# Order of TensorE's steps: during a gated attention the other stream goes first whenever its next step should be ready

## The edit

`choose_order` now keeps for each stream whether its last step was a gated unit. Among the streams that should be ready, one whose last step was a gated unit comes after one whose last step was not; the time of the last step decides only between equals. Steps, costs and delays stay as they are.

```diff
--- before.py
+++ after.py
@@ -149,11 +149,13 @@
 
 def choose_order(streams):
 
+
     order, now, ready, last = [], 0.0, [HEAD_START * s for s in range(STREAMS)], [0.0] * STREAMS
+    gated = [False] * STREAMS
     running = list(range(STREAMS))
     while running:
         at = [s for s in running if ready[s] <= now]
-        s = min(at, key=lambda s: last[s]) if at else min(running, key=lambda s: ready[s])
+        s = min(at, key=lambda s: (gated[s], last[s])) if at else min(running, key=lambda s: ready[s])
         begin = max(now, ready[s])
         step = next(streams[s], None)
         if step is None:
@@ -161,7 +163,7 @@
             continue
         name, cost, delay = step
         now = begin + cost
-        last[s], ready[s] = now, now + delay
+        last[s], ready[s], gated[s] = now, now + delay, name == "gated unit"
         order.append((s, name))
     return order
```

## What the kernel has to compute

```python
x = x + _L0_xattn_ref(_layernorm(x), ctx, ctx, ...)     # causal attention
x = x + _L0_ffn_ref(_layernorm(x), ...)                 # mixture, 2 of 8 experts
x = x + _L1_xattn_ref(_layernorm(x), ctx, ctx, ...)
x = x + _L1_ffn_ref(_layernorm(x), ...)
x = x + _L2_xattn_ref(_layernorm(x), ctx, ...)          # self attention, attention over ctx, ffn
x = x + _L2_ffn_ref(_layernorm(x), ...)                 # the gated attention
x = x + _L3_xattn_ref(_layernorm(x), ctx, ctx, ...)     # rotated, window of 64
x = x + _L3_ffn_ref(_layernorm(x), ...)

def _L2_ffn_ref(x, ...):
    ...
    expert_mask = (jax.nn.one_hot(ti, NE, dtype=probs.dtype) * tp[..., None]).sum(-2)
    gates = jnp.moveaxis(expert_mask, -1, 0)
    def expert_step(acc, params):
        ...
        scores = jnp.einsum('bhqd,bhkd->bhqk', q, k) * scale
        p = jax.nn.softmax(scores, axis=-1)
        o = jnp.einsum('bhqk,bhkd->bhqd', p, v)
        o = o.transpose(0, 2, 1, 3).reshape(B, S, E) @ ow.T + ob_
        return (acc + o * g[..., None], None)
```

## Where the time went without the edit

| | before |
|---|---|
| median of three runs | 3449.07 us (3444.51 to 3456.27) |
| profiled execution, own time | 3452.55 us |
| profiled execution, span | 3450.7 us, mean granted clock 0.925 |
| TensorE matmul busy (PE) | 2847.6 us, 83% |
| TensorE weight load (PEld) | 2076.5 us, 60% |
| VectorE (DVE) | 1969.7 us, 57% |
| ScalarE (ACT) | 1446.4 us, 42% |
| GpSimd (POOL) | 635.8 us, 18% |

### Its profile

One profiled execution on the slowest core, in us unless ns is written; L12 is line 12 of the kernel. 1 busy time (PEld: TensorE's weight loads), 2 busy tenths in 40 slices (PEclk: granted clock), 3 DMA queues, 4 the chain that ended last, 5 costly groups with the idle time before them and its releaser, 6 DMA issues.

```text
span 3450.7 us, 63998 instructions
## 1 busy us (share of the span) xinstructions
PE 2847.6 (83%) x24306; PEld 2076.5 (60%) x24306; DVE 1969.7 (57%) x6642; ACT 1446.4 (42%) x3218; POOL 635.8 (18%) x853
## 2 busy tenths in 40 slices
PE   5888888866786998988988988988988988987953
PEld 2344666634574875765765755755755755756842
DVE  2566444456544456656656666666666666655432
ACT  1344434333474854434434434334434434435621
POOL 0122112222312011111111111111111111111043
PEclk8898999977898999999999999999999999999987
DMA  7300646400373710000000000000000000003464
GB/s 253 113 23 22 189 139 196 142 21 21 122 226 101 230 34 8 2 9 7 3 9 7 3 9 7 3 9 8 3 9 7 3 9 4 3 4 107 136 185 130
DMA packets 146511, 217.08 MB, mean 63 GB/s; under 512 B 20376, under 2 KB 99232, under 8 KB 146080
## 3 DMA queue, kind: packets, MB, share of 16 engines
q1 hardware_dynamic: 133920, 187.80, 17.9%
q0 software_dynamic: 12288, 25.19, 2.4%
HBM read 159.83 MB, written 53.08 MB: 62 GB/s over the span
## 4 chain that ended last, share of the span: by engine, by line
PE 56%; DVE 18%; ACT 13%; issue 5%; DMA 3%; SPq 2%; another core or an unknown queue 2%; POOL 1%; DVEq 0%; POOLq 0%; ACTq 0%
ACT ex L1130 5%; PE bank L594 5%; PE bank L443 5%; PE bank L610 5%; PE bank L381 4%; DVE mx L1594 4%; PE bank L387 4%; PE bank L536 4%; PE bank L463 3%; PE bank L544 3%; PE bank L447 3%; PE bank L453 3%; PE bank L372 2%; DMA expert<-in_moe 2%; PE bank L426 2%
## 5 line engine op out<-in xcount | busy, mean ns | idle before, releaser
L1130 ACT ACTIVATE ex<-bank 128x512 f32<-128x512 f32 x896 | 486.3, 600 | 644.2 <-PE bank L453 434.8
L1594 DVE TENSOR_REDUCE mx<-bank 128x4 bf16<-128x512 f32 x640 | 408.3, 684 | 103.9 <-PE bank L432 58.4
L943 POOL TENSOR_TENSOR rstd<-vare,power 128x2 f32<-128x2 f32 x192 | 136.0, 708 | 1454.4 <-DVE vare L1387 1454.4
L536 PE MATMUL bank<-qm,expert 128*128 128x128 f32 x1872 | 259.0, 282 | 32.7 <-DMA expert<-in_moe 26.8
L1009 POOL TENSOR_TENSOR oT<-oT 128x128 f32<-128x128 f32 x256 | 118.9, 465 | 833.2 <-DVE oT L1710 833.2
L610 PE MATMUL bank<-ev,ex 128*128 128x65 f32 x2048 | 266.2, 273 | 0.4 <-ACT ex L1130 0.4
L536 PEld LDWEIGHTS bank<-qm,expert 128*128 128x128 f32 x1872 | 233.4, 195 | 50.4 <-DMA expert<-in_moe 39.3
L952 POOL DMA_INDIRECT sent<-tail_tok,pos x192 | 191.1, 995 | 392.7 <-DVE pos L1522 348.8
L610 PEld LDWEIGHTS bank<-ev,ex 128*128 128x128 f32 x2048 | 257.3, 192 | 8.4 <-DVE mx L1594 2.1
L426 PE MATMUL bank<-km,qb 32*128 32x512 bf16 x640 | 135.8, 431 | 134.6 <-DVE mx L1594 40.6
L381 PE MATMUL bank<-hT,wproj 128*128 128x256 f32 x736 | 228.9, 406 | 17.0 <-ACT hT L1093 8.3
(11 more groups left out here) (208 smaller groups left out, 5216.5 us busy)
## 6 DMA issues: line engine op xcount, KB each, us to landing
expert<-in_moe SPq DMA_DIRECT2D x78, 578.0 KB
expert<-in_moe SPq DMA_DIRECT2D x78, 512.0 KB
expert<-in_moe SPq DMA_DIRECT2D x78, 384.0 KB
sent<-zeros SPq DMA_DIRECT2D x8, 2560.0 KB, 9.1
ex<-sent SPq DMA_DIRECT2D x234, 64.0 KB
answered<-qm SPq DMA_DIRECT2D x234, 64.0 KB
ctxT<-ctx_kept SPq DMA_DIRECT2D x32, 128.0 KB
wproj<-in_wproj SPq DMA_DIRECT2D x1, 3328.0 KB
```

Of the source, the lines that this page charges most:

```text
L536: mm = nc.tensor.matmul(ps[:, chunk(c)], expert[s][:, t % SLOTS, chunk(c)], t_turned[s][:, t % 2, :], start=True, stop=True)
L1130: give(nc.scalar.activation(ex[s][:, i], ps[:].rearrange("p (i q) -> p i q", i=4), ACT.Exp, scale=SCALE), *key)
L1594: give(nc.vector.tensor_reduce(mx[s][:, b, HB * i:HB * i + HB], ps[:].rearrange("p (i k) -> p i k", i=HB), AX.X, ALU.max), *k, "s", b, i)
```

## Forecast, written ahead of the run

TensorE was taken as full in gated stretches, with idle time to cover elsewhere. Per period, 1.0 us for three steps and about 0.3 us for the clock, over seven periods an estimated 9 us: 3440 us, range 3415 to 3461.

## Measured

New time over old: 1.0279, so slower.

The changed kernel took 3548.97 us (median of 8 runs, 3539.55 to 3556.22) against 3453.33 us before (8 runs): a ratio of 1.0279, 95% interval 1.0262 to 1.0295. The prediction was 3440 us with a range up to 3461 us.

What follows compares the result with a forecast made beforehand.

Steps and rivals of the forecast that it cites:

- three more steps of the other stream: Per period of about 256 us: steps leaving the uncovered stretch to run under gated units, 1.0 us won for three.
- collisions elsewhere: Outside the places counted: a shifted order also changes collisions there; the prediction gave no size, saying it can't price them.
- the sum: Per period: 1.0 us for three covered steps and about 0.3 us for the clock; over seven periods an estimated 9 us.
- The count of three: Gated stretches, per period: one weighing place in the first, score pair and weighing in the second; three gated units spared.
- a delay of zero: First pair of score matmuls and first weighing of an attention: the new order differs only after such a step.
- 0.34 us a step: Uncovered 116 us stretch: about 60 steps with some 20 us of TensorE idle, so 0.34 us each.
- The clock was put at 0.3 us won a period: TensorE's clock, 0.94 and 0.93 in the stretches without gated units: about 0.3 us won per period.
- The risk that was named: Three places a period: back-to-back score steps expose two 684 ns VectorE reductions each; 29 us lost, 3469 us; slower chance 0.21.

## Afterwards

### Why the prediction was wrong

The prediction said that the new rule spares three gated units in a period of 256 us, that three more steps of the other stream come under their cover, and that this wins 9 us (3440 us). It left collisions elsewhere out of the sum, as it could not price them. As the strongest way to a slower end it named score steps issued back to back that fill the shared banks and wait for VectorE (3469 us). The kernel became 96 us slower (ratio 1.0279).

**The cause.** Most of the loss, 71 to 78 of the 96 us, comes from where the two streams meet in the stretch behind stream 0's gated attention, in which neither stream has gated units. The rule brings stream 1 two steps further during stream 0's gated attention, and from there on the fixed order pairs other steps with each other. With the order before, and only the stretch from stream 0's gated attention to stream 1's taken from the changed kernel, the kernel took 3565.71 us against 3453.28; with only that stretch put back in the changed kernel it took 3472.86 us instead of 3548.97. The first of these is more than the whole change; its cut leaves four steps of stream 1 in a row, which is a likely reason. Adding the parts one after another to the kernel before gives:

| turns taken from the changed kernel | ratio to before | this part adds |
|---|---|---|
| stream 0's gated attentions | 0.9977 | -8 us |
| and the first half of the stretch behind them | 1.0044 | +23 us |
| and its second half | 1.0183 | +48 us |
| and stream 1's gated attentions (the whole change) | 1.0279 | +33 us |

Each part is a difference of two ratios, and by their intervals it is uncertain by some 6 to 9 us.

**The second half, +48 us.** There stream 1's two feed-forward steps no longer alternate with steps of stream 0; they follow each other, and stream 0's turn and projection (a transpose of its normed rows and the product behind it) follow in a block too. Each result is needed by the next step of its own stream, and nothing stands between. TensorE's matmuls in that stretch of the changed kernel, in order of time (start us, us, instruction, idle before and what ended it):

```profile
2409.66 0.59 PE L743 MATMUL bank<-hT,wf 128*128 128x256 f32 x2
2411.27 2.02 PE L752 MATMUL bank<-wf,hid 128*128 128x128 f32 x16 [1.02 <-ACT hid L1307]
2413.13 1.03 PE L374 MATMUL bank<-masks,identb 128*128 128x512 bf16 x4
2415.00 0.44 PE L377 MATMUL bank<-ident,h_tok 128*128 128x128 f32 x2 [0.84 <-DVE h_tok L1395]
...
2419.05 0.39 PE L428 MATMUL bank<-km,qb 32*128 32x512 bf16 x2 [1.57 <-DVE km L1438]
...
2422.18 0.61 PE L428 MATMUL bank<-km,qb 32*128 32x512 bf16 x2 [1.79 <-DVE mx L1596]
```

The four waits shown are 5.2 us in 13 us. In the same half the kernel before waited nowhere for `hid` or `km`, and less for `mx` (total us, times, longest):

```profile
PE bank L426 <- DVE mx L1594: 0.9, 1, 0.9
```

Busy time and clock of the changed kernel from there (columns: PE, PEld, DVE, ACT, POOL, granted clock, DMA share, GB/s):

```profile
2412.00:2416.00 4.00, 2.96 (x21) 1.91 (x19) 2.68 (x12) 0.38 (x1) 0.72 (x1) 1.00 0.00 0
2416.00:2420.00 4.00, 2.43 (x16) 1.77 (x15) 2.41 (x8) 2.50 (x7) 0.00 (x0) 1.00 0.00 0
2420.00:2424.00 4.00, 1.96 (x7) 0.55 (x7) 3.15 (x11) 0.00 (x0) 2.01 (x3) 0.52 0.00 2
2424.00:2428.00 4.00, 3.12 (x9) 1.06 (x10) 3.76 (x15) 0.22 (x1) 1.65 (x2) 0.50 0.18 49
```

TensorE was busy for 2.96 and 2.43 of 4 us, and then the clock stood at 0.50, that is 1.2 of 2.4 GHz. The kernel before enters the same place busy for 4.00 and 3.64 of 4 us. Its clock falls there too, after its own lull, but for 7 us against 10, and only once, where the changed kernel has a second fall of 7 us before stream 1's gated attention:

```profile
2346.00:2350.00 4.00, 4.00 (x22) 3.28 (x23) 2.58 (x8) 2.68 (x7) 0.00 (x0) 1.00 0.00 0
2350.00:2354.00 4.00, 3.64 (x29) 3.03 (x28) 3.10 (x14) 2.34 (x7) 0.16 (x1) 1.00 0.00 0
2354.00:2358.00 4.00, 2.16 (x8) 0.49 (x8) 3.56 (x12) 0.21 (x1) 2.52 (x3) 0.88 0.11 31
```

The Trainium skill, page "TensorE: Matmul & The Clock Gate", section "What's actually happening", says that the clock is gated by how busy the engine has recently been, down to 1.2 GHz. These rows agree: the fall follows the poorly filled stretch. Rows further down show such a stretch without a fall.

**Stream 1's gated attentions, +33 us.** Their last three gated units now stand in a row, since stream 0 has already done the steps that parted them. So TensorE waits once for 3.1 us for the mixed sums that GpSimd adds up, where the kernel before has no wait above 0.7 us (TensorE's waits after, then the longest before: total us, times, longest):

```profile
PE bank L366 <- POOL oT L1011: 3.1, 1, 3.1
...
PE bank L364 <- DVE wts L1496: 0.7, 1, 0.7
```

Over the whole stage (1200:3150) this line of matmuls waited 21.9 us for GpSimd after, and not at all before (busy us, mean ns, idle before):

```profile
L366 PE MATMUL bank<-ident,oT 128*128 128x128 f32 x238 | 48.4, 286 | 25.4 <-POOL oT L1011 21.9 <-DVE logit L1465 3.5
...
L364 PE MATMUL bank<-ident,oT 128*128 128x128 f32 x240 | 47.1, 278 | 0.0
```

The clock is 0.74 in the 9 us behind it and was 1.00 before, and those 9 us are full of matmuls.

**Point by point.**
- That more steps come under cover and that this wins was right: with stream 0's gated attentions alone in the new order the kernel took 3445.66 us, 8 us less than before (ratio 0.9977, 4 to 12 us by its interval). The count of three was not. In the order before, one gated unit stands between two steps of the other stream behind a delay of zero at 29 places, four in a full period: three in stream 0's gated attention and one in stream 1's. The count went by a window of the trace before that ended at 2272 us, and the last ten us of stream 0's gated attention hold the first score matmuls of another attention (line 426 on PE: busy, count, granted clock, DMA share, GB/s).

```profile
2272.00:2282.00 10.00, 1.17 (x6) 1.00 0.07 18
```

- That the 8 us measured lie near the 9 us forecast is partly luck: only two steps a period were moved in that kernel, for which the sum would give 6 us.
- That the order changes only behind a delay of zero, and that the sum may leave out collisions elsewhere, was the step that failed. The turn differs at 574 of 1,778 places. The sum counted idle time by its average, 0.34 us a step, as if the other steps kept their partners; their new partners cost 71 us in the stretch without gated units and 33 us in stream 1's gated attentions.
- The clock was put at 0.3 us won a period. Instead matmuls were busy for 8.9 us longer a period, nearly all of which fits the longer time at half the clock, and 4.6 us of idle time came on top: together the 13.5 us by which the period grew.
- The risk that was named is not what happened. With the gated unit moved behind the two steps at those 29 places and nothing else changed, the kernel took 3456.64 us, ratio 1.0006 (0.9994 to 1.0019), against 29 us feared. TensorE's waits for the reductions before score matmuls even fell, from 20.2 to 11.3 us.
- The range of 3415 to 3461 us was too narrow for a change that re-plans a third of an order.

**What stays open.** No kernel held the clock up while keeping the new order, so how the 96 us would split between new waits and slower matmuls if the clock never fell is read from traces, not tried. Nor does a poorly filled stretch always bring a fall, as these rows of the kernel before show (columns as above):

```profile
2052.00:2056.00 4.00, 1.68 (x9) 0.57 (x9) 3.75 (x15) 0.00 (x0) 0.71 (x1) 1.00 0.00 0
2056.00:2060.00 4.00, 2.78 (x13) 1.08 (x11) 3.96 (x13) 0.41 (x1) 0.00 (x0) 1.00 0.00 0
2060.00:2064.00 4.00, 2.72 (x14) 1.02 (x18) 3.30 (x9) 2.00 (x6) 0.00 (x0) 1.00 0.00 0
```

With the first half of the stretch added to stream 0's gated attentions in the new order, that half had less idle time than without it (9.6 against 10.6 us a period), and yet its clock loss (length times one minus the clock) was 5.4 us larger; why is not shown.

### What to carry to other kernels

A rule that changes one choice in a fixed interleaving is a change of the whole interleaving behind it. Before pricing it, print both orders, count the turns that differ, and ask for each stretch that changed which steps now stand beside each other and whether a step still has other work between itself and the one that feeds it. To find out which part of a new order costs, freeze both orders as lists of turns and transplant one stretch at a time; a cut that leaves a seam (several steps of one stream in a row) must be read with care, and adding the stretches one after another avoided that seam here.

### What the runs showed that was not expected

- With 4.6 us of new idle time a period, in waits of at most 3.1 us each, came 8.9 us more in the same matmuls: the smaller part of the loss is the waiting itself.
- Filling all four shared banks back to back beside a gated attention cost nothing measurable (ratio 1.0006), although VectorE needs 684 ns for each bank. It moved waits rather than adding them: 8.9 us less for the reductions and 15.9 us more for the mixed sums, some 2 us at each of eight places.
- The new turns kept to stream 0's gated attentions alone make the kernel 0.23% faster (interval 0.11% to 0.34%).
